# A graph layer with mixture-of-experts on one core: neighbour sums by edge counts for 28 of 49 tiles, and expert results added into the rows by scatters

### What does this kernel compute?

```
xn  = layernorm(x)
neigh_mean[d] = mean over the edges (s -> d) of xn[s]
gnn  = relu([xn, neigh_mean] @ W + b), each row divided by its norm
mix  = v + q2 @ (k2^T v) / sqrt(N), then @ W_out + b_out   (k2, q2: normalised squares of centred keys and queries)
x1   = x + gnn + mix
x2   = layernorm(x1);  p = softmax(x2 @ router^T);  the two best of 8 experts, gates g1, g2 = p1/(p1+p2), p2/(p1+p2)
out  = x1 + sum over the two of g * (silu(x2 @ w1[e]) * (x2 @ w3[e])) @ w2[e]
```

### What was edited?

**28 tiles by counts.** The first 28 tiles (TC = 28) no longer gather. For each tile a matrix of counts is built: how many edges lead from source s to destination d, for all 6272 sources and the tile's 128 destinations. Two destinations (a pair) are treated at a time. Their edges, 128 places from a start that is a multiple of 16, are compared with the 128 lane numbers (which lane the source has) and with 98 keys (which of 49 source tiles, for which of the two destinations); one matmul of the two one-hot matrices gives the pair's counts. 5 pairs make a step, 13 steps a tile. ACT copies a step's counts from PSUM to SBUF as float16. When a tile's counts are complete, PE multiplies the 49 count matrices with the normalised rows, which still lie in the arena, high and low half: 98 matmuls with no gather. The other 21 tiles go as before.

**Preparing the edge lists.** In the start ACT compares, 14 times, 1664 positions with a threshold (`signs`); PE and DVE turn the source numbers into edge order, source and destination are packed into one integer, stored, laid out again as overlapping windows (`EW`, 12512 rows of 512 bytes) by a DMA from ACT's queue, and POOL fetches two times 14 indirect rows. A check (`validity`) sends a tile back to the run-time loop if a pair's edges don't fit its 128 places or the edges aren't sorted. In the reference's own input the fullest pair needs 113 of 128 places, so no tile goes back.

**Order.** The gathers of the 21 tiles are due every 54 of the plan's microseconds per tile from 90 on, the counts every 32.5 per tile from 310 on, an update's stages stand 5 apart, and batches are taken in the order in which their tiles are ready.

**Weights.** The split goes in 48 pieces of half the size with two buffers; the search for the greatest value has two buffers instead of four. Seven experts are loaded into the arena once the counts no longer need the rows; the eighth after the block table.

**Experts' results.** A routed row now carries its node number, its first expert and its gates (1040 bytes instead of 1024). Per block, DVE takes node numbers and gates out of it, ACT scales by the gate while it copies out of PSUM (two copies of 256 columns), and POOL adds the two halves of the block into the rows in memory with two scatters that accumulate, each waiting for the one before it. `expert_out` and the 98 gathers are gone; the end part loads 13 groups of four tiles, turns them, copies with ACT and DVE and stores 512 KB at a time.

```diff
+TC = 28
+PAIRS = P // 2
+PG = 5
+STEPS = -(-PAIRS // PG)
+AS = 4
+AKEYS = 2 * TILES
+CR = 3
+GATHER_FIRST, GATHER_TILE = 900, 540
+COUNT_FIRST, COUNT_TILE = 3103, 325
 def plan():
-    group, first = 4.9, 78.0
+    group = GATHER_TILE / 10 / GROUPS
+    for t in range(TC, TILES):
+        ...
+    step = COUNT_TILE / 10 / STEPS
+    for t in range(TC):
+        for i in range(STEPS):
+            at = count_time(t) + step * i
+            items.append((at - 2 * step, "pairs", (t, i)))
+            items.append((at - 0.02, "count", (t, i)))
+            items.append((at + 0.5 * step, "spread", (t, i)))
-        gap = 6.0 if b < BATCHES - 1 else 3.0
+        gap = 5.0 if b < BATCHES - 1 else 3.0
 @block.sync
+                if name == "experts":
+                    sp.wait_ge(s_cag, TC)
+                    ...
+                    for e in range(EXP - 1):
+                        load_expert(e)
 @block.gpsimd
-            for t in range(TILES):
-                ...
-                    pool.indirect_dma_start(yg[t % NY][0:n, k, :], None, YT, ...)
+            for b in range(NBLK):
+                pool.wait_ge(s_ye, b + 1)
+                for i in range(2):
+                    if b or i:
+                        pool.wait_ge(s_acc, 32 * b + 16 * i)
+                    pool.indirect_dma_start(X1, bass.IndirectOffsetOnAxis(ap=node[:, b % NGR, i:i + 1], axis=0),
+                                            yb[b % 2][:, i, :], None, compute_op=ALU.add).then_inc(s_acc, 16)
 @block.scalar
+                if g > 5:
+                    for k in range(2 * (g - 6), 2 * (g - 5)):
+                        act.wait_ge(s_dm, 32)
+                        act.drain()
+                        act.activation(signs, lastb, ACT.Sign, bias=firsts[:, 1, k:k + 1], accum_out=firsts[:, 2, k:k + 1])
+            def spread(t, i):
+                ...
+                act.wait_ge(s_cb, k + 1)
+                act.activation(counts[t % 2][:, :, 2 * PG * i:2 * PG * i + n],
+                               CB[k % 2][:, 0:n * TILES].rearrange("p (d a) -> p a d", a=TILES), ACT.Copy).then_inc(s_cev, 1)
             def evacuate(b):
                 act.wait_ge(s_f2, JT * b + JT)
+                act.wait_ge(s_gate, b + 1)
                 if b > 1:
-                    act.wait_ge(s_yst[b % 2], 16 * (b // 2))
+                    act.wait_ge(s_acc, 32 * (b - 1))
+                for i in range(2):
+                    last = act.activation(yb[b % 2][:, i, :], YB[b % 2][:, i * C:(i + 1) * C], ACT.Copy,
+                                          scale=gate[:, b % NGR, i:i + 1])
 @block.tensor
+            def build(t, i):
+                k = STEPS * t + i
+                pe.wait_ge(s_chot, k + 1)
+                if k > 1:
+                    pe.wait_ge(s_cev, k - 1)
+                for m in range(step_pairs(i)):
+                    last = pe.matmul(CB[k % 2][:, m * AKEYS:(m + 1) * AKEYS], hotb[:, k % CR, m, :], hota[:, k % CR, m, :], ...)
+            def total(t, i):
+                if i == 0:
+                    pe.wait_ge(s_cev, STEPS * (t + 1))
+                    ...
+                for a in range(AS * i, min(AS * i + AS, TILES)):
+                    pe.matmul(CAG[:, 0:C], counts[t % 2][:, a, :], xhl[:, a, 0:C], ...)
+                    last = pe.matmul(CAG[:, 0:C + 1], counts[t % 2][:, a, :], xhl[:, a, C:2 * C + 1], ...)
 @block.vector
+            def pairs_hot(t, i):
+                ...
+                if k >= CR:
+                    dve.wait_ge(s_cb, k - CR + 1)
+                for to, cols, key in ((hotb, P, 0), (hota, AKEYS, 1)):
+                    last = dve.tensor_tensor(to[...], lane[...], keyt[...], ALU.is_equal)    # float16 in, float16 out
```

More of the change, by code:

```diff
@@ L53 @@
 JT = FULL + 1
+RW = 2 * C + 8
+NGR = 4
 HE = JT * P
@@ L90, in plan @@
     items = []
-    group, first = 4.9, 78.0
[L92 to L104, removed]
+    group = GATHER_TILE / 10 / GROUPS
+    for t in range(TC, TILES):
+        for i in range(GROUPS):
+            at = gather_time(t) + group * i
+            items.append((at - 2.9 * group, "gather", (t, i)))
+            items.append((at - 1.4 * group, "hot", (t, i)))
+            items.append((at - 0.01, "sum", (t, i)))
+        items.append((gather_time(t) - 6.5 * group, "window", (t,)))
+        items.append((gather_time(t), "extra", (t,)))
+        items.append((gather_time(t + 1) - group + 0.6, "neighbours", (t,)))
+    step = COUNT_TILE / 10 / STEPS
[5 more added lines that the diff above has]
+            items.append((at + 0.5 * step, "spread", (t, i)))
+        items.append((count_time(t + 1), "extra", (t,)))
+        items.append((count_time(t + 2) - step + 0.5 if t < TC - 1 else count_time(TC) + 12, "totals", (t,)))
+    items += [(count_time(TC) - 0.02 + 0.8 * i, "count", (TC, i)) for i in range(STEPS)]
+    for i in range(4):
+        items.append((70 + 2 * i, "linear", (i,)))
+    items.append((93, "slide", ()))
+    items += [(125, "starts", ()), (165, "windows", ()), (200, "valid", ()), (206, "decode", (0,)), (212, "decode", (1,))]
+    items += [(222 + 2 * i, "columns", (i,)) for i in range(-(-KG // 4))]
+    for k in range(NODE_GROUPS + 2):
+        items.append((75 + 13.0 * k, "keys", (k,)))
+    mixed = 75 + 13.0 * (NODE_GROUPS + 2)
     items.append((mixed, "mix", ()))
@@ L969, in _ @@
                     sum_group(*a)
+                if name == "extra":
+                    sum_extra(*a)
+                if name == "linear":
+                    linear(*a)
+                if name == "columns":
+                    key_columns(*a)
+                if name == "valid":
+                    pe.wait_ge(s_bad, 1)
+                    pe.matmul(CAG[:, 0:TC], ones16[:, :], bad[:, :], start=True, stop=True).then_inc(s_inv, 1)
+                if name == "count":
+                    if a[0] < TC:
+                        build(*a)
+                    if a[0]:
+                        total(a[0] - 1, a[1])
                 if name == "keys":
@@ L1469, in update @@
                     link()
-                    for k in range(2):
-                        dve.tensor_tensor(gates[:, tiles[0]:tiles[0] + n, k], posf[:, k, 0:n], col(3), ALU.mult)
+                    for k, v in ((2, col(4)), (3, posf[:, 1, 0:n])):
+                        dve.tensor_tensor(xrf[:, 0:n, C + k], v, col(3), ALU.mult)
+                    dve.drain().then_inc(s_pos, 1)
             def pad_rows():
```

843 lines of the change are left out of this document (584 added, 259 removed).

### What does the profiler show before the change?

How to read it: one execution, slowest core, us unless ns; L and a number is a source line. 1 busy time by engine, 2 the same in 40 slices (tenths; PEclk the granted TensorE clock), 3 DMA queues, 4 the chain that set the end, 5 groups by cost and what they waited for, 6 DMA issues and landing times.

```text
span 3433.8 us, 41147 instructions
## 1 busy us (share of the span) xinstructions
PE 1933.2 (56%) x12524; PEld 1483.0 (43%) x12524; DVE 1137.4 (33%) x3241; ACT 567.8 (17%) x1466; POOL 1877.1 (55%) x1886
## 2 busy tenths in 40 slices
PE   0897435363534536363543536353436999999952
PEld 0785223141422414141322314142235989999931
DVE  7225635231221313131131313122142444444433
ACT  4221012110000001010000101000012444444421
POOL 0666676777777776777777777777730000000046
PEclk9997656565655656565555656565567999999975
DMA  6445767733333333333333333333363111111146
GB/s 203 132 124 173 239 197 265 243 97 100 111 102 115 99 114 98 114 98 102 116 98 114 102 114 97 101 108 103 115 201 141 45 45 45 45 44 45 45 128 184
DMA packets 222972, 408.63 MB, mean 119 GB/s; under 512 B 58662, under 2 KB 150782, under 8 KB 221734
## 3 DMA queue, kind: packets, MB, share of 16 engines
q0 software_dynamic: 90144, 244.10, 24.6%
q1 hardware_dynamic: 132614, 161.82, 14.2%
HBM read 328.74 MB, written 77.00 MB: 118 GB/s over the span
## 4 chain that ended last, share of the span: by engine, by line
POOL 36%; PE 33%; issue 14%; DVE 6%; DMA 5%; ACT 1%; DVEq 1%; POOLq 1%; PEld 1%; PEldq 1%; SPq 0%; ACTq 0%
POOL rows L596 30%; PE bank L1018 4%; PE bank L1020 4%; PE bank L1019 4%; DMA rows<-xn_split,srcw 3%; POOL neigh L648 3%; PE bank L928 3%; POOL routed L637 3%; PE bank L1033 2%; PE bank L1035 2%; PE bank L1034 2%; PE bank L898 2%; PE bank L916 2%; PE bank L938 2%; DVEq L1064 1%
## 5 line engine op out<-in xcount | busy, mean ns | idle before, releaser
L596 POOL DMA_INDIRECT rows<-xn_split,srcw x1666 | 1676.8, 1006 | 693.7 <-issue 497.4
L816 PE MATMUL bank<-rows,hot 128*128 128x256 f16 x1666 | 612.9, 378 | 1134.0 <-DMA rows<-xn_split,srcw 1091.5
L816 PEld LDWEIGHTS bank<-rows,hot 128*128 128x128 f16 x1666 | 216.7, 130 | 1339.9 <-DMA rows<-xn_split,srcw 1085.8
L1321 DVE TENSOR_TENSOR hot<-lane,dstf 128x512 f16<-128x512 f16 (+1 forms) x441 | 282.8, 659 | 1046.7 <-PE bank L818 1043.4
L818 PE MATMUL bank<-rows,hot 128*128 128x257 f16 x1666 | 624.6, 385 | 0.0
L648 POOL DMA_INDIRECT neigh<-expert_out,ypos x98 | 96.5, 985 | 767.5 <-DMA expert_out<-xnt 737.9
L1018 PE MATMUL bank<-rows,arena 128*128 128x256 f16 x1344 | 367.6, 274 | 1.0 <-DVE rows L1572 1.0
L1019 PE MATMUL bank<-rows,arena 128*128 128x256 f16 x1344 | 367.5, 273 | 0.0
L1020 PE MATMUL bank<-rows,arena 128*128 128x256 f16 x1344 | 367.5, 273 | 0.0
L1561 DVE SCALAR_TENSOR_TENSOR xt<-bank,cst,xt 128x256 f32<-128x256 f32 x336 | 162.5, 484 | 380.3 <-ACT xt L769 380.3
L818 PEld LDWEIGHTS bank<-rows,hot 128*128 128x128 f16 x1666 | 217.4, 131 | 70.3
(11 more groups left out here) (255 smaller groups left out, 2351.1 us busy)
## 6 DMA issues: line engine op xcount, KB each, us to landing
rows<-xn_split,srcw POOLq DMA_INDIRECT x1666
w_split<-arena SPq DMA_DIRECT2D x24, 768.0 KB, 4.2
arena<-w_split SPq DMA_DIRECT2D x8, 2304.0 KB, 16.2
arena<-in_wT SPq DMA_DIRECT2D x24, 688.0 KB, 6.5
arena<-in_wT SPq DMA_DIRECT2D x24, 640.0 KB
rows<-routed SPq DMA_DIRECT2D x56, 256.0 KB, 2.7
expert_out<-xnt SPq DMA_DIRECT2D x56, 256.0 KB, 2.2
xt<-in_x SPq DMA_DIRECT2D x49, 128.0 KB, 3.7
```

The costliest lines, as they stand in the source:

```text
L596: pool.indirect_dma_start(rows[:, g * WG + m, 0:2 * C], None, XH, bass.IndirectOffsetOnAxis(ap=srcw[:, t % 2, e:e + 1], axis=0))\
L816: pe.matmul(AG[:, 0:C], hot[:, g, m, :], r[:, 0:C], start=(i == 0 and m == 0), stop=False, skip_group_check=True)
L1321: dve.tensor_tensor(hot[:, i % RG, 0:n, :], lane[:, None, :].broadcast_to((P, n, P)), dstf[:, t % 2, WG * i:WG * i + n, None].broadcast_to ...
```

### How fast was the old version?

| | us |
|---|---|
| median of 3 runs | 3443.05 |
| lowest, highest | 3435.76, 3444.84 |
| time of the profiled execution | 3435.44 |
| its span in the profile | 3433.8 |

### What did the forecast say?

POOL's count of DMAs was taken to bound the long middle before. After: counts start at 370, long part 1092 paced by PE, 98 to the blocks, blocks 686, end 85; span 2331, time 2340 us, range 2170 to 2550.

### What happened to the run time?

Run time went down by 29.3%.

| | us |
|---|---|
| median after (2432.01 to 2434.99) | 2433.16 |
| median before, on the same chip (3435.76 to 3444.84) | 3443.91 |
| after / before | 0.707, 95% interval 0.706 to 0.708 |
| span of the profiled execution after | 2433.4 |
| forecast | 2340 (2170 to 2550) |

What follows compares the result with a forecast made beforehand.

Steps and rivals of the forecast that it cites:

- the likeliest case: Whole kernel: PE's work with its stops sets the long part, giving 2340 us; chance 0.45.
- PE, not POOL, paces that stretch: Start, preparing edge lists: POOL's 28 indirect rows cost it 35 us, but PE sets the time there.
- So PE paces the part at 91: Long part: PE needs 91 us per update, ahead of POOL at 81 and DVE at 64; 1092 us.
- the hold on gathers: Long part: gathers starting inside DVE's two-input comparisons wait, 0.2 us each, 11 us of POOL per update.
- E and B: Long part: PE's waits for DVE's stages E and B, 9 us each before; the new hand-over stop taken as 14.
- the low bound that I chose: Blocks: a pair of scatters takes 6.8 us, hidden inside a block's 12.25, so blocks stay at 686 us.
- One element a cycle: Rival, long part: DVE's comparisons run at half the assumed rate, 107 us per update, 2530 us in all; chance 0.15.
- POOL paces: Rival, long part: PE keeps its clock and fills its stops, POOL's 81 us per update decides, 2220; chance 0.27.
- Scatters outlast a block: Rival, blocks: a pair of scatters takes 14.0 us, over a block's 12.25, giving 2440 us; chance 0.10.
- Slower by the scatters: Rival, blocks: accumulating scatters take 24.78 us to land, a pair 51.6, giving 4540 us; chance 0.02.
- Back to the loop: Rival: the 28 counted tiles are sent back to the one-column loop, costing over 5500 us; chance 0.01.
- The clock: Long part: PE's clock expected above 0.85; staying near 0.6 would make the forecast wrong; lower level throughout gives 1800 us.

Runs made afterwards that it cites:

- e14: e7 with 7 instead of 5 plan units between an update's stages for the first nine updates; 2303.9 us.
- e7: Changed kernel with stage E earlier, scales and low halves later, POOL's blank row prepared in the start, and four one-hot buffers instead of three; 2362.5 us.
- e4: Changed kernel with the count steps' keys read with a step of zero instead of as two stored copies; 2532.6 us.
- e6: Changed kernel with each block's two accumulating scatters done twice, one after the other; 2741.8 us.
- e12: Changed kernel with 40 wide matmuls of constants put on PE into the stop before stage F of each update; 2430.3 us.
- e10: Changed kernel without the wide product of each count matrix with the rows' high half, 1372 matmuls left out; 2433.3 us.

### Why was the prediction right or wrong?

The time lies in the range, but that is in part luck: the step on which the likeliest case stands was wrong, and errors of opposite sign made up for some of it.

**The start: right sum, wrong parts.** A comparison takes 1.85 us with its accumulator, where I took 2.0. ACT's timeline shows the pitch, from 55.74 to 57.59:

```profile
55.74 1.68 ACT L847 ACTIVATE arena<-neigh,firsts 128x1664 f16<-128x1664 f32 x1
57.33 0.19 ACT L847 ACTIVATION_READ_ACCUMULATOR arena<-neigh,firsts 128x1 f32 x1
57.59 1.68 ACT L847 ACTIVATE arena<-neigh,firsts 128x1664 f16<-128x1664 f32 x1
```

Twelve of them make 22 us on ACT, much as worked out. ACT's last rows are done at 94.1 instead of 72.4. But the first gather came at 99.0, only 11 us later than before: it had stood 15.6 us behind ACT and now stands 5.0, slack that I didn't look for. And the mixing came at 333.8 instead of 324, since "PE, not POOL, paces that stretch" was false: with half the gathers it is at 305. So POOL's 28 indirect rows, 35 us by my own count, seem to have had no room to hide in; no run leaves them out.

**The long part: the step that failed is "So PE paces the part at 91".** I added PE's work to its stops and compared that with the sums of POOL and DVE, as if the fullest engine set one common pace. The single terms were near: a count step on DVE takes 0.90 us as taken (0.490 + 0.405), the hold on gathers is smaller (1030 ns in the mean, 0.08 instead of 0.2 us above the median of 946), and PE is busy for 883 us, where 12 x 77 = 924 stood in the sum. The stops came to 27 us an update instead of 14: those that I named, E and B, took 9.6, and those for one-hots, ACT's copies, rows and means, which I hadn't priced, the rest. But 107 us less of PE brought nothing, and some 350 us less of POOL 48. What the runs fit instead is two regimes in turn. From A to F an update runs through its own hand-overs, 40 us when alone and 49 to 54 in the mean with other work beside it (43 to 65 for single updates), whichever engine's work was changed; outside, the work goes at about the pace of the list, 641 us for 651 units. In the forecast's terms, 11 times A to F had 11 x 30 = 330 us and took 569, 239 too many; what lies outside had 762 and took 641, which gave 121 back. The difference is the 118 of the table. e14, built on that reading, moved the long part from e7's 1148 to 1088 us.

**What stays open.** Outside A to F no engine was shown to be alone in front: slower comparisons cost 84 us there, half the gathers gave 43, half the products 17. Per us of work changed, DVE's cost most (84 for 208; POOL's 43 for 350; PE's 17 for 107); the mixture wasn't resolved. Nor was the share of e7's two untested edits, nor how much of e14's gain belongs to the stages behind F.

**To the blocks, and the blocks: right.** 106 us for 98, not followed further. Then 685.5 us, scatters hidden at 8.6 us a pair, nearer to the low bound that I chose (6.8) than to 14.0.

**End part: too long by 28.** 13 groups of 1 MB took 38.6 us at 311 GB/s. I had used 183, the rate of the old end part with its 98 gathers, as if it were a limit of the transfers. The last scatters went the other way: 18.8 us from the blocks to the first turn, where I had 8.

**The rivals.** *One element a cycle* was priced at 2530, and e4, which makes it so, took 2532.6, but that is luck: the ways written there are small in it (a hold of 0.21 us a gather, 1157 ns in the mean against the clean 946, where 0.32 was expected; PE's wait for E 119 instead of 112 us in the whole run), and most of the 99 us lie outside A to F. *POOL paces*: refuted for the long part, in the start POOL has a share. *Scatters outlast a block*: refuted at 8.6 us a pair, and e6 shows that the blocks do lengthen when the chain of scatters is longer than 12.25. *Slower by the scatters*: refuted too, they land after 3.8 us in the median. *Back to the loop*: no tile went, POOL issued 714 gathers, 34 for each of the 21 tiles. The clock, below which I saw the main danger, was 0.87 in the long part, and e12 suggests that it cost little.

### What carries over to other kernels?

Where in-order engines hand work round, don't compare the engines' sums and let the largest pace the whole: first look for the chain whose length hardly changes whatever else is in the list, measure it from first to last hand-over, best at a place where nothing lies beside it, and compare that with the time that the list gives it. A wait taken away alone shows what stood behind it, so look in the new trace for the wait that took its place, and don't count on the time that the old one had. Setting the stages of such a chain further apart in the order is a one-line edit and gave more here (59 us) than removing any single stop (22 at most).

### What did the runs show of the hardware?

- In e10 work was taken from a PE that waits anyway, and its clock fell: 107 us less work in the long part, 140 us more at the lower level, and the same time.
- A comparison of 16-bit operands with a step of zero in the last dimension takes 0.82 us for 640 elements, with stored pairs 0.49.
- An accumulating scatter of 128 rows of 1 KB took 1.55 us of POOL, a plain one 1.02 before and 1.04 after, and a chain of accumulating ones ran at 4.3 us each.
- On POOL an iota between indirect DMAs, with an all-reduce behind it, had 7.3 and 6.5 us of issue before the two, 14 us in which no gather started. The all-reduce alone between gathers had none (e7).
